# A vision tower's state-space stage: root mean square per token, positions added by TensorE, scans without separator columns

### What is the reference?

```python
h = einsum('bnd,de->bne', patches, W) + b + pos_emb            # 64 images x 36 tokens x 192
bc = x @ W_bc;  B_sel, C_sel = bc[..., :16], bc[..., 16:]
delta = softplus(x @ W_dt @ W_dtp + b_dt)
delta = delta * rsqrt(mean(delta * delta, axis=-1) + 1e-6) * rms_scale
delta = center + half_range * tanh((delta - center) / half_range)
half = 0.5 * delta[..., None] * A;  denom = 1.0 - half
A_bar = (1.0 + half) / denom
B_bar = sqrt(delta[..., None]) * B_sel[:, :, None, :] / denom
Bx = B_bar * (0.5 * (x + x_prev))[..., None]
h_t = A_bar_t * h_(t-1) + Bx_t                                 # scan over the 36 tokens
y = sum(C_sel[:, :, None, :] * all_h, axis=-1) + D_param * x
```

### What does the change do?

The root mean square, before a row of 296 columns replicated over 128 partitions, is computed with one token per partition: TensorE contracts the squares against a column of ones in three blocks of 128 tokens, GpSimd raises the 128 x 3 result to the power -0.5, ScalarE puts it on diagonals, and TensorE spreads these over all rows. rms_scale moves into the scale of the tanh. The positions are added in PSUM by a thirteenth and fourteenth matmul of the embedding, and ScalarE copies the tokens out instead of VectorE. Softplus's last addition moves to GpSimd. v, ch and the matmuls on them leave out the separator columns (864 of 888). The spread of u for the fourth step of an octet is issued ahead of the last state sum of the octet before. The embedding's matmuls are spread over other steps.

```diff
-                        mm.then_inc(s_emb, 1)
+                        if not after and half == 0:
+                            pe.wait_ge(s_id, 16)
+                            pe.wait_ge(s_setup, 1)
+                        nc.tensor.matmul(images(bank(7 - half, 128, W)), id_sb[:, :],
+                                         pos_sb[:, half, :].unsqueeze(1).to_broadcast([128, OCT, SLOT]), start=False,
+                                         stop=True).then_inc(s_emb, 1)
...
-                    nc.tensor.matmul(bank(6, 128, W), ones_sb[:, :], ze[:, 0, :], start=True, stop=False)
-                    nc.tensor.matmul(bank(6, 128, W), half_ones[:, :], ze[:, 1, :], start=False,
-                                     stop=True).then_inc(s_ms, 1)
+                    for i in range(MS):
+                        nc.tensor.matmul(bank(6, 128, 1, i), ze_all[:, i * 128:(i + 1) * 128], ones_sb[:, 0:1],
+                                         start=True, stop=False)
+                        mm = nc.tensor.matmul(bank(6, 128, 1, i), ze_all[:, W + i * 128:W + (i + 1) * 128],
+                                              half_ones[:, 0:1], start=False, stop=True)
+                    mm.then_inc(s_ms, 1)
+                if part == 5:
+                    pe.wait_ge(s_diag, x + 1)
+                    for i in range(MS):
+                        n = min(128, W - i * 128)
+                        mm = nc.tensor.matmul(bank(6, 128, n, RS_AT + i * 128), ones_sb[:, :], rs_diag[:, i, 0:n],
+                                              start=True, stop=True)
+                    mm.then_inc(s_rsb, 1)
...
-                    mm = nc.tensor.matmul(bank(i, 128, W), spread[rows, q, :], u[rows, par, k * W:(k + 1) * W],
+                    mm = nc.tensor.matmul(images(bank(i, 128, W))[:, :, 1:], spread[rows, q, :],
+                                          images(u[rows, par, k * W:(k + 1) * W])[:, :, 1:],
...
+                if next_states:
+                    pe.wait_ge(s_v, (o + 1) * STEPS + AHEAD)
+                    spread_u(1 - par, AHEAD)
                 add_states(o, par, STEPS - 1)
...
-            PROJECT_A, PROJECT_B = {1: 2, 2: 3}, {}
-            EMBED_A, EMBED_B = {4: (3, 5), 5: (7, 9), 6: (10, 12)}, {3: (0, 3), 4: (5, 7), 5: (9, 10)}
+            PROJECT_A, PROJECT_B = {1: 2, 2: 3}, {3: 5}
+            EMBED_A, EMBED_B = {4: (4, 5), 5: (6, 8), 6: (10, 12)}, {2: (0, 2), 3: (2, 4), 4: (5, 6), 5: (8, 10)}
...
+            def tokens(x, par, k):
+                act.wait_ge(s_emb, x * 2 + k + 1)
+                fn(xt[:, par, k, :], psum[:, 7 - k, 0:W], ACT.Copy, s_xt)
...
+                    fn(idle[0:1, 14:15], clamp_bias[0:1, 0:1], ACT.Tanh)
                     act.wait_ge(s_ms, x + 1)
-
-                    fn(rt[:, :], psum[:, 6, 0:W], ACT.Ln, s_msact, scale=1.0 / D, bias=ms_eps[:, 0:1])
-                    act.wait_ge(s_msact, x * 2 + 1)
-                    fn(rs[:, :], rt[:, :], ACT.Exp, s_msact, scale=-0.5)
+                    fn(ms[:, :], psum[:, 6, 0:MS], ACT.Identity, s_msact, scale=1.0 / D, bias=ms_eps[:, 0:1])
+                if part == 3:
+                    if behind:
+                        act.wait_ge(s_rsb, x)
+                    act.wait_ge(s_rs, x + 1)
+                    for i in range(MS):
+                        n = min(128, W - i * 128)
+                        d = fn(rs_diag[:, i, 0:n], id_sb[:, 0:n], ACT.Identity, scale=rs[:, i:i + 1])
+                    d.then_inc(s_diag, 1)
                 if part == 4:
 
-                    act.wait_ge(s_rms, x * 5 + 5)
-                    fn(zr[:, :, :], dl[:, :, :], ACT.Tanh, s_tanh, scale=1.0 / HALF, bias=clamp_bias[:, 0:1])
-                    act.wait_ge(s_tanh, x + 1)
+                    act.wait_ge(s_rms, x + 1)
+                    for k in range(2):
+                        fn(zr[:, k, :], dl[:, k, :], ACT.Tanh, s_tanh, scale=rms_scale[:, k:k + 1],
+                           bias=clamp_bias[:, 0:1])
+                    act.wait_ge(s_tanh, x * 2 + 2)
...
-            PREPARE_AT = {0: (0,), 1: (1,), 2: (2,), 3: (4,)}
+            PREPARE_AT = {0: (0,), 1: (1,), 2: (2, 3), 3: (4,)}
+            TOKENS_AT = {5: 0, 6: 1}
...
+            def softplus(x):
+                pool.wait_ge(s_sp, x * 6 + 6)
+                nc.gpsimd.tensor_tensor(dl.rearrange("p k w -> p (k w)"), dl.rearrange("p k w -> p (k w)"),
+                                        zr.rearrange("p k w -> p (k w)"), ALU.add).then_inc(s_spv, 1)
+
+            def root(x):
+                pool.wait_ge(s_msact, x + 1)
+                nc.gpsimd.tensor_tensor(rs[:, :], ms[:, :], minus_half[:, 0:1].to_broadcast([128, MS]),
+                                        ALU.pow).then_inc(s_rs, 1)
+
             def octet(o, par, next_states, rests={}):
                 for m in range(STEPS):
+                    if next_states and m == 2:
+                        root(o + 1)
...
+                    if next_states and m == 1:
+                        softplus(o + 1)
...
-            def tokens(x, par, k):
-
-                dve.wait_ge(s_emb, x * 2 + k + 1)
-                V.tensor_tensor(images(xt[:, par, k, :]), images(psum[:, 7 - k, 0:W]),
-                                pos_sb[:, k, :].unsqueeze(1).to_broadcast([128, OCT, SLOT]), ALU.add).then_inc(s_xt, 1)
-
             def states(x, par, part):
-                if part == 1:
-
-                    dve.wait_ge(s_sp, x * 6 + 6)
-                    V.tensor_tensor(f3(dl[:, :, :]), f3(dl[:, :, :]), f3(zr[:, :, :]), ALU.add).then_inc(s_spv, 1)
                 if part == 6:
 
-                    dve.wait_ge(s_msact, x * 2 + 2)
-                    V.scalar_tensor_tensor(out=rt[:, :], in0=rs[:, :], scalar=-0.5 / D, in1=rs[:, :],
-                                           op0=ALU.mult, op1=ALU.mult).then_inc(s_rms, 1)
-                    dve.wait_ge(s_rms, x * 5 + 1)
-                    V.scalar_tensor_tensor(out=rt[:, :], in0=psum[:, 6, 0:W], scalar=1e-6 * D, in1=rt[:, :],
-                                           op0=ALU.add, op1=ALU.mult).then_inc(s_rms, 1)
-                if part == 4:
-                    dve.wait_ge(s_rms, x * 5 + 2)
-                    V.scalar_tensor_tensor(out=rs[:, :], in0=rt[:, :], scalar=1.5, in1=rs[:, :],
-                                           op0=ALU.add, op1=ALU.mult).then_inc(s_rms, 1)
-                    dve.wait_ge(s_rms, x * 5 + 3)
-                    for k in range(2):
-                        V.scalar_tensor_tensor(out=dl[:, k, :], in0=dl[:, k, :],
-                                               scalar=vec[:, V_RMS + k:V_RMS + k + 1], in1=rs[:, :],
-                                               op0=ALU.mult, op1=ALU.mult).then_inc(s_rms, 1)
-            def w3(ap):
-                return ap.rearrange("p (i w) -> p i w", w=W)
+                    dve.wait_ge(s_rsb, x + 1)
+                    V.tensor_tensor(dl[:, :, :], dl[:, :, :], psum[:, 6, RS_AT:RS_AT + W].unsqueeze(1).to_broadcast([128, 2, W]),
+                                    ALU.mult).then_inc(s_rms, 1)
+            def tokens_of(ap):
+                return ap.rearrange("p (i n s) -> p i n s", n=OCT, s=SLOT)[:, :, :, 1:]
 
             def make_v(o, par, m):
                 dve.wait_ge(s_b, o * STEPS + m + 1)
@@ -961,8 +1004,10 @@
                     dve.wait_ge(s_bcact, o + 1)
                 if not (isinstance(o, int) and o * STEPS + m < 2):
                     dve.wait_ge(s_vs, o * STEPS + m - 1)
-                V.tensor_tensor(w3(v[:, m % 2, 0:3 * W]), psum[:, 0:3, 0:W],
-                                b_rows[:, par, 0:W].unsqueeze(1).to_broadcast([128, 3, W]), ALU.mult).then_inc(s_v, 1)
+                V.tensor_tensor(tokens_of(v[:, m % 2, 0:3 * W]),
+                                psum[:, 0:3, 0:W].rearrange("p i (n s) -> p i n s", s=SLOT)[:, :, :, 1:],
+                                images(b_rows[:, par, 0:W])[:, :, 1:].unsqueeze(1)
+                                .to_broadcast([128, 3, OCT, PATCHES]), ALU.mult).then_inc(s_v, 1)
...
+                    if next_states and m == 3:
+                        states(o + 1, 1 - par, 6)
...
-                    V.tensor_tensor(ch[:, m % 2], h[:, :, :], psum[:, 3, 0:W].unsqueeze(1).to_broadcast([128, 3, W]),
-                                    ALU.mult).then_inc(s_ch, 1)
+                    V.tensor_tensor(tokens_of(f3(ch[:, m % 2])), tokens_of(f3(h[:, :, :])),
+                                    images(psum[:, 3, 0:W])[:, :, 1:].unsqueeze(1)
+                                    .to_broadcast([128, 3, OCT, PATCHES]), ALU.mult).then_inc(s_ch, 1)
```

More of the change, by code:

```diff
@@ L48 @@
 PIECES = 2 * GRP
+MS = -(-W // 128)
+RS_AT = 8
 V_ALOW, V_AHIGH, V_BDT, V_RMS, V_D, V_TB, V_BIAS, V_TAIL, V_N = 0, 16, 24, 26, 28, 30, 32, 33, 34
@@ L103, in vit_tower @@
         clamp_bias = sb("clamp_bias", [128, 1])
+        rms_scale = sb("rms_scale", [128, 2])
         idle = sb("idle", [1, 16])
@@ L122, in vit_tower @@
         zr = scan_sb("zr", [128, 2, W])
-        ze = scan_sb("ze", [128, 2, W])
```

(79 more changed lines are left out.)

### What does the profiler show before the change?

The page is one execution under the profiler, slowest core; times in us unless marked ns, Lnnn a source line. Parts: engine busy times, 40 slices in busy tenths (PEclk is TensorE's granted clock), DMA queues, the critical chain, the costliest instruction groups (busy, mean ns, idle before and its releaser), DMA issues.

```text
span 618.1 us, 8609 instructions
## 1 busy us (share of the span) xinstructions
PE 494.9 (80%) x2595; PEld 343.8 (56%) x2595; DVE 500.9 (81%) x937; ACT 292.2 (47%) x536; POOL 182.4 (30%) x193
## 2 busy tenths in 40 slices
PE   7777877777888867786466366969999999999995
PEld 5533333333434423342122033669999999999994
DVE  2457999999999999999989848487777777787783
ACT  1557476565764657646762132423334343343341
POOL 0022453434434344343555641101111111110100
PEclk9887789998789899889567555979999999999998
DMA  6144380823708246093462130000000000000000
GB/s 200 52 119 132 96 215 14 223 75 101 208 12 226 71 97 153 13 211 124 105 147 97 37 103 0 1 1 7 6 13 6 6 13 6 6 13 6 12 8 13
DMA packets 17448, 45.56 MB, mean 74 GB/s; under 512 B 2801, under 2 KB 6993, under 8 KB 17431
## 3 DMA queue, kind: packets, MB, share of 16 engines
q1 hardware_dynamic: 16503, 45.03, 27.5%
q10 hardware_dynamic: 928, 0.33, 0.2%
HBM read 41.76 MB, written 3.59 MB: 73 GB/s over the span
## 4 chain that ended last, share of the span: by engine, by line
PE 49%; DVE 19%; issue 15%; ACT 6%; DMA 5%; POOL 3%; SPq 1%; DVEq 1%; POOLq 0%; ACTq 0%
PE psum L549 22%; PE psum L577 6%; DVE ch L992 6%; DVE h L982 4%; DVE v L964 3%; PE psum L328 3%; DMA abar<-lnd_rows 3%; PE psum L360 2%; PE psum L560 2%; PE psum L400 2%; ACT L609 2%; DMA raw_rest<-in_w_rest_dram 1%; ACT ze L609 1%; DMA patch_sb<-in_patches_dram 1%; PE psum L521 1%
## 5 line engine op out<-in xcount | busy, mean ns | idle before, releaser
L794 POOL TENSOR_TENSOR vsum<-v 128x888 f32<-128x888 f32 x63 | 105.0, 1667 | 184.2 <-DVE h L982 159.6
L982 DVE TENSOR_TENSOR_SCAN h<-abar,vsum 128x888 f32<-128x888 f32 x64 | 135.5, 2117 | 3.7
L609 ACT ACTIVATE abar<-abar,decay_bias 128x288 f32<-128x288 f32 x186 | 85.6, 526 | 64.8 <-DMA abar<-lnd_rows 64.8
L360 PE MATMUL psum<-u,spread 32*128 32x296 f32 x384 | 54.9, 504 | 52.3 <-DVE v L964 49.1
L964 DVE TENSOR_TENSOR v<-psum,b_rows 128x888 f32<-128x888 f32 x64 | 67.9, 1060 | 8.8 <-PE psum L360 8.8
L609 ACT ACTIVATE h<-psum 128x576 f32<-128x576 f32 x54 | 35.2, 651 | 77.7 <-PE psum L549 77.7
L360 PEld LDWEIGHTS psum<-u,spread 32*128 32x128 f32 x384 | 21.6, 201 | 85.9 <-DVE v L964 75.6
L400 PE MATMUL psum<-ch,gather 128*32 128x296 f32 x384 | 51.5, 482 | 21.2 <-DVE ch L992 21.2
L992 DVE TENSOR_TENSOR ch<-h,psum 128x888 f32<-128x888 f32 x64 | 68.3, 1068 | 0.1
L328 PE MATMUL psum<-patch_sb,w_tok_sb 128*128 128x296 f32 x192 | 64.8, 472 | 0.7 <-DMA patch_sb<-in_patches_dram 0.7
L1185 DVE TENSOR_TENSOR prod<-psum,h 128x576 f32<-128x576 f32 x54 | 40.9, 758 | 20.0 <-ACT h L609 20.0
(11 more groups left out here) (199 smaller groups left out, 851.1 us busy)
## 6 DMA issues: line engine op xcount, KB each, us to landing
abar<-lnd_rows SPq DMA_DIRECT2D x62, 444.0 KB, 8.2
patch_sb<-in_patches_dram SPq DMA_DIRECT2D x7, 888.0 KB, 10.9
lnd_rows<-lnd SPq DMA_DIRECT2D x48, 37.0 KB
raw_low<-in_w_low_dram SPq DMA_DIRECT2D x3, 576.0 KB
raw_tail<-in_w_tail_dram SPq DMA_DIRECT2D x3, 576.0 KB
out_dram<-ot SPq DMA_DIRECT2D x18, 96.0 KB, 1.6
raw_rest<-in_w_rest_dram SPq DMA_DIRECT2D x3, 297.0 KB
patch_sb<-in_patches_dram SPq DMA_DIRECT2D x2, 444.0 KB, 5.6
```

The source lines that it names most:

```text
L360: mm = nc.tensor.matmul(bank(i, 128, W), spread[rows, q, :], u[rows, par, k * W:(k + 1) * W], start=True, stop=True, tile_position=(r * 32 ...
L609: i = nc.scalar.activation(out, in_, f, **kw)
L794: nc.gpsimd.tensor_tensor(vsum[:, m % 2], v[:, m % 2, 0:3 * W], v[:, m % 2, 1:3 * W + 1], ALU.add).then_inc(s_vs, 1)
L982: V.tensor_tensor_scan(f3(h[:, :, :]), f3(abar[:, m % AB]), vsum[:, m % 2], 0.0, ALU.mult, ALU.add).then_inc(s_h, 1)
```

### How fast was the old version?

| | before |
|---|---|
| time, median of 3 (us) | 620.33 (619.48 to 621.53) |
| profiled execution, its own time (us) | 619.89 |
| its span (us) | 618.1 |
| PE busy | 494.9 us, 80% |
| DVE busy | 500.9 us, 81% |
| ACT busy | 292.2 us, 47% |
| POOL busy | 182.4 us, 30% |

### What was expected?

VectorE was taken to bound the state-space stretch: 36 us saved (16.6 preparation, 5.4 tokens, 3.7 separators, 10.3 waits) less 10.5 us of new waits leaves 25.5 us, so 595 us, range 586 to 606.

### Did it help?

Change in run time: +2.6%.

The changed kernel takes 635.65 us (median of 4 runs, 635.27 to 640.84) against 620.71 us before (median of 4 runs, the three of the table above and one more). The ratio estimated from all these runs is 1.0262, with a 95% interval of 1.0206 to 1.0318; the ratio of the medians is 1.024. It is slower by about 15 us where a gain of 25 was forecast. The profiled execution took 635.27 us, with a span of 633.3 us (before: 619.89 and 618.1).

A forecast was written before the change was run, and what follows sets the result against it.

The forecast's parts named there:

- The step that failed: State-space stretch: VectorE is the limit, so work taken off it shortens the span almost one for one, barring a new wait.
- Work saved on VectorE: State-space stretch: operations taken off VectorE, 16.6 us in the preparation, 5.4 for token additions, 3.7 for separator columns.
- the preparation: Preparing the next octet: dl's scalings, softplus's addition and power operations leave VectorE, one multiplication returns; 16.6 us net for seven octets.
- the tokens: The loop's twelve token additions go from VectorE to ScalarE, 12 x 454 ns, saving 5.4 us.
- the separators: VectorE's v and ch drop 24 of 888 columns, some 29 ns an operation, 3.7 us over 128 operations.
- Waits that would go: VectorE's waits for ScalarE's rs and most of v's wait for the spread of u vanish; 10.3 us for seven octets.
- a new wait of 1.5 us per octet: VectorE waits at the root mean square's longer chain or the spread of the next u; 10.5 us in all.
- The start: The kernel's part before the state space: should hardly change.
- The part behind the stage: The kernel's part behind the state space: should hardly change.
- The way to slower: TensorE and the three-engine round trip hold VectorE up 6.5 us an octet, 45 against 36 saved; about 630 us; slower 0.03.

### Why was the prediction wrong?

The prediction was a gain of 25 us (595 us, 586 to 606); the kernel became 15 us slower.

**The main cause.** In the kernel after, the period of an octet is set by the chain of small operations that prepares the next octet: projection, softplus, squares, root mean square, tanh, logarithm, exponential, u. Here u is GpSimd's last operation of that chain; GpSimd, in the order of its list, adds v's neighbouring columns (vsum) for VectorE only after it. The time from u's start to the next octet's first scan hardly varies from octet to octet (15.0 to 15.9 us); the time from the first scan to u grew from 22.2 to 25.2 us in a typical octet. The new root mean square lengthened it: with that alone put back as it was, the kernel took 612.33 us, 23.3 us less than the changed one and less than before. Most of that length lies in one place of TensorE's list: the matmuls that carry the root over all rows stood behind a spread, a correction and a state sum, 2.0 to 4.1 us after their input was ready. With only these matmuls moved to the front of that step, the kernel took 619.29 us: 16.4 us came back with not one operation less. TensorE's clock rose with that move (0.82 to 0.86 in the stage), so the order and the clock share this figure in a proportion that no run shows.

**The step that failed** is the one that let the work taken off VectorE shorten the span almost one for one, "as long as no new wait takes its place", and then set only 1.5 us an octet for a new wait. The work did go, 25.0 us. But the two new waits that came, for the root's matmuls and for vsum, measured 30.7 us in seven octets, 4.4 us each, and the scans, which the sum left at nothing, grew by 11.1 us. VectorE was full before, and the prediction took it that VectorE would stay the limit; once the list was shorter, the chain was the limit, and the same change had made it longer. That VectorE's idle time is only the mark of it is shown by a kernel in which the multiplication was moved behind v and ch: the wait of 20.1 us at the multiplication vanished, v's waits grew from 14.9 to 36.5 us, and the time was 636.18 us. How near to the limit the old chain was is not shown: with the old root mean square and the rest of the change, octets take 37.6 us and VectorE idles 1.4 us in each, so there VectorE is still nearly full.

**The terms of the sum.**

- Work saved on VectorE, forecast as 25.7 us (16.6 for the preparation, 5.4 for the tokens, 3.7 for the separators): right. Its operations without the scans fell by 25.0 us in the stage.
- Waits that would go, 10.3 us, and a new wait of 1.5 us per octet, 10.5 us: together no change. Measured: VectorE's idle time in the stage grew by 23.7 us, from 17.7 to 41.4. The place of the new wait was named rightly (the spread of the root behind TensorE's list); it measured 20.1 us in seven octets, 0.4 to 7.5 each. VectorE's v waited another 10.6 us for vsum, and in the trace that wait stands behind a collision: u came later among the scans, the vsum behind it fell under a running scan and took about 3.37 us in all seven octets, where the kernel before has 1.67 and no such wait. The old waits for ScalarE's rs and for the spread of u shrank by 7.8 us, from 12.1 to 4.3.
- Not in the sum at all: the scans, 11.1 us longer. A scan takes 2.0 us by itself. Where a GpSimd operation over wide tiles had begun before it, it takes up to 3.23 us, longer by about as much as the GpSimd operation still has to run: one that had 1.38 us to go made a scan of 3.23. In the kernel before 11 of 64 scans took 2.49 us or more in this way, after 26. The Trainium skill has the rule ("SBUF — State Buffer", "SBUF: two separate sides"): a VectorE operation with two SBUF inputs and a GpSimd operation that reads SBUF exclude each other for a whole instruction. The trace agrees for the wide tiles, also in that v and ch, which read PSUM and one SBUF tile, keep their 1.03 to 1.06 us beside a running vsum. It does not for GpSimd's power of 128 x 3 elements: two scans that began 0.47 and 0.83 us before its end took 2.01 and 2.03 us. How much of the 15 us the collisions alone make is not shown: with softplus's addition back on VectorE (630.46 us) 5.2 us came back, of which 1.4 us in the scans.
- The start, forecast as unchanged: 4.0 us later, as TensorE's list holds half an embedding, which ran at half clock (5.85 us), ahead of the matmuls that spread the root. With the old root mean square the first scan was back at 42.79 us, against 42.22 before and 46.21 after. The part behind the stage was 2.3 us shorter, close to the forecast of no change.

**The way to slower** that the prediction named, TensorE and the round trip over three engines holding VectorE up for about 630 us in all, is what happened in kind, with the collisions of GpSimd and VectorE on top; its chance of 0.03 was far too small, for a chain of that many hand-overs beside an engine already full.

What stays open: with the matmuls moved to the front (619.29 us) the kernel is still 24 us above the forecast. The totals of that kernel's trace, against the kernel before, have the scans 12.6 us longer (148.1 against 135.5), VectorE's idle time in the stage 6.8 us longer (24.5 against 17.7, with 7.9 us of waiting for vsum that was not there before), and the first scan 5.4 us later. That is 24.8 us, against a forecast that had all three unchanged; it is a reading of the trace, and no run took these away.

### What carries over to other kernels?

When the fullest engine is relieved, look for what was just below it: measure the time from an iteration's start to each milestone of the next one's preparation, and see which interval stays the same when the iterations differ. A round trip over several engines costs not its operations but its place in each engine's list; a step that others wait for belongs ahead of work whose results are needed later, and here that one move was worth 16 us of 636. Moving work to GpSimd also moves when it runs, and beside VectorE operations on two SBUF tiles that is not free: here 11.1 us in the scans and 10.6 us of waits for vsum.

### What did the runs show of the hardware?

- A scan over two SBUF tiles (128 x 888) takes 2.0 us alone and up to 3.23 us behind a GpSimd operation that was already running; GpSimd's addition of 592 columns took 2.90 us under a scan, against 1.44, and its addition of 888 columns (vsum) about 3.37 against 1.67. Which of the two begins first decides who is held up.
- Few elements did not make the new steps short. The mean square, six products of one column each, took TensorE 1.5 us (223.11 to 224.61 us in the octet shown): the 128 x 128 squares are loaded as weights, two loads of 0.30 us together for each product, and the products follow each other every 0.22 to 0.24 us. The two products over 296 columns took 1.26 us before (210.47 to 211.73 us in the octet that starts at 199.34). GpSimd's power of 128 x 3 elements took 0.86 us.
